# Graph attention with a routed feed-forward layer: the order of the gate's operations on VectorE and of its transposes on TensorE

**Profile.** How to read it: one execution, slowest core, us unless ns; L and a number is a source line. 1 busy time by engine, 2 the same in 40 slices (tenths; PEclk the granted TensorE clock), 3 DMA queues, 4 the chain that set the end, 5 groups by cost and what they waited for, 6 DMA issues and landing times. The chain is left out here.

```text
span 681.4 us, 16076 instructions
## 1 busy us (share of the span) xinstructions
PE 603.5 (89%) x4170; PEld 497.9 (73%) x4170; DVE 512.5 (75%) x2132; ACT 461.0 (68%) x972; POOL 404.7 (59%) x553
## 2 busy tenths in 40 slices
PE   3879999999999999999999761499999999999993
PEld 2657777777777777777777540399999999899993
DVE  4688999999999999999999736356565655555651
ACT  1559999999999999999999851354545454535350
POOL 5132776767676767677676555035656565555566
PEclk9989999999999999999999976699999999999997
DMA  5531312121212213131210012213232333232320
GB/s 144 149 84 33 91 52 87 57 83 60 81 62 60 83 48 91 53 91 53 87 56 25 26 33 64 64 42 84 75 83 78 81 79 79 71 80 73 81 57 29
DMA packets 66346, 47.84 MB, mean 70 GB/s; under 512 B 9144, under 2 KB 60856, under 8 KB 66259
## 3 DMA queue, kind: packets, MB, share of 16 engines
q1 hardware_dynamic: 56626, 29.15, 16.1%
q0 software_dynamic: 8480, 17.13, 7.9%
q10 hardware_dynamic: 1152, 0.54, 0.3%
HBM read 29.13 MB, written 18.17 MB: 69 GB/s over the span
## 5 line engine op out<-in xcount | busy, mean ns | idle before, releaser
L424 POOL DMA_INDIRECT rows<-rowb,desti x128 | 140.3, 1096 | 105.3 <-DVE desti L1096 74.0
L838 ACT ACTIVATE hT<-ps,b1f 128x512 f32<-128x512 f32 x136 | 92.2, 690 | 121.0 <-PE ps L571 120.3
L451 POOL DMA_INDIRECT out<-xb,desti x136 | 132.6, 975 | 49.7 <-issue 49.1
L690 PE MATMUL ps<-wd,hT 128*128 x1088 | 126.9, 275 | 0.0
L690 PEld LDWEIGHTS ps<-wd,hT 128*128 128x128 f32 x1088 | 124.2, 192 | 0.1
L569 PE MATMUL ps<-xT_hi,w_hi 128*128 128x512 f32 x264 | 115.0, 436 | 7.2 <-ACT xT_hi L778 3.0
L571 PE MATMUL ps<-xT_lo,w_hi 128*128 128x512 f32 x264 | 105.8, 401 | 0.0
L570 PE MATMUL ps<-xT_hi,w_lo 128*128 128x512 f32 x264 | 105.7, 400 | 0.0
L787 ACT ACTIVATE hT<-ps,b1f 128x512 f32<-128x512 f32 x128 | 81.1, 693 | 1.4 <-PE ps L571 0.9
L1193 DVE TENSOR_TENSOR xT_lo<-ps,xT_hi 128x512 fp32r<-128x512 f32 x34 | 23.5, 691 | 66.0 <-PE ps L658 58.4
L569 PEld LDWEIGHTS ps<-xT_hi,w_hi 128*128 128x128 f32 x264 | 50.8, 192 | 23.5 <-issue 6.0
(11 more groups left out here) (147 smaller groups left out, 1345.1 us busy)
## 6 DMA issues: line engine op xcount, KB each, us to landing
rowb<-rows SPq DMA_DIRECT2D x132, 66.0 KB
xb<-x SPq DMA_DIRECT2D x32, 256.0 KB, 2.9
adjb<-adj SPq DMA_DIRECT2D x32, 256.0 KB, 3.3
out<-xb,desti POOLq DMA_INDIRECT x136, 2.3
rows<-rowb,desti POOLq DMA_INDIRECT x128, 2.3
bd<-L_ffn_bd SPq DMA_DIRECT2D x1, 512.0 KB, 5.6
rows<-padrow ACTq DMA_DIRECT2D x4, 66.0 KB, 1.8
rows<-padrow SPq DMA_DIRECT2D x4, 66.0 KB, 2.0
```

The lines of the kernel that those rows point to most:

```text
L424: nc.gpsimd.indirect_dma_start(rows[:, :], bass.IndirectOffsetOnAxis(desti[:, g.ring, b:b + 1], 0), rowb[:, g.ring, b, :], None, bounds_ch ...
L451: nc.gpsimd.indirect_dma_start(out_rows[:, :], bass.IndirectOffsetOnAxis(ctok[:, q.ring, b:b + 1], 0), cout[:, q.ring, b, :], None, bounds ...
L690: m = nc.tensor.matmul(bank(B_Y + q.two)[:, b, :], chT[:, q.two, h, b * P:(b + 1) * P], wd[:, bass.ds(w * (NCH * C) + h * C, C)], start=(h ...
L838: nc.scalar.activation(chT[:, q.two, h, :], ps[:, B_CHID + h, :], ACT.Gelu, bias=b1f[:, h:h + 1]).then_inc(C_["hid"], 1)
```

**Old kernel.**

| what | value |
|---|---|
| median of three runs | 682.2 us (681.0 to 683.38) |
| the profiled execution, its own time | 683.18 us |
| its span | 681.4 us |
| busy over the span: PE, DVE, ACT, POOL | 603.5, 512.5, 461.0, 404.7 us |
| busy in 120 to 180 us (graph stage): PE, DVE, ACT, POOL | 57.5, 58.1, 56.2, 42.2 of 60 us |
| graph stage, steady slots | from about 60 to about 360 us |
| the normalisation `xn` (L1014) of two slots six apart | starts at 204.29 and 273.78 us |
| second stage | from about 420 us |

**Task.**

```python
# graph layer, f = layernorm(x)
h = f @ W
logits = (h @ a_1).T + h @ a_2 + (h @ a_12) @ h.T
e = where(adj > 0, leaky_relu(logits, 0.2), -9e15)
x = x + elu(f @ W_1 + (softmax(e) @ f) @ W_2)
# feed-forward layer, xf = layernorm(x)
H = gelu(xf @ W1 + b1)                 # 128 -> 512
probs = softmax(H @ Wg + bg)           # 512 -> 8, the gate
assign = argmax(probs)
out = x + probs[assign] * (H @ Wd[assign] + bd[assign])
```

**Modification.** On TensorE the gate's transposes move from between `t_g` and chunks 2 and 3 to ahead of chunk 0. On VectorE the gate's seven steps start two operations earlier and are spread out between the aggregation, the two halves of the statistics (which is split for this), the maximum, the second aggregation and the mask. What is computed stays the same.

```diff
@@ TensorE, slot @@
                 t_pT(t)
+                t_gate(t)
                 t_hid(t, (0,))
                 t_hid(t, (1,))
                 t_g(t)
-                t_gate(t)
                 t_hid(t, (2, 3))
@@ VectorE @@
-            def d_stats(t):
+            def d_stats(t, tiles=range(TPG)):
                 g = back(t, 0, NG)
                 if g is None:
                     return
-                x_ready(g)
-                after(dve, S["var_eps"], g, 2)
-                for b in range(TPG):
+                if tiles[0] == 0:
+                    x_ready(g)
+                    after(dve, S["var_eps"], g, 2)
+                for b in tiles:
                     m = V.bn_stats(bn[:, g.two, b, :], xb[:, g.ring, b, :])
-                m.then_inc(S["bn_ok"], 1)
+                if tiles[-1] == TPG - 1:
+                    m.then_inc(S["bn_ok"], 1)
@@ VectorE, slot @@
                 d_leaky(t)
+                d_gate(t, 0)
                 d_aggr2(t)
+                d_gate(t, 1)
                 if not filling:
-                    d_stats(t)
-                d_gate(t, 0)
+                    d_stats(t, (0, 1))
+                d_gate(t, 2)
+                if not filling:
+                    d_stats(t, (2, 3))
+                d_gate(t, 3)
+                d_max(t)
+                d_gate(t, 4)
                 if not filling:
                     d_aggr(t)
-                d_gate(t, 1)
-                d_max(t)
-                d_gate(t, 2)
+                d_gate(t, 5)
                 d_mask(t)
-                d_gate(t, 3)
-                d_gate(t, 4)
-                d_gate(t, 5)
                 d_gate(t, 6)
```

**Outcome.** Run time stayed within half a per cent, up by 0.35%.

The changed kernel took 684.68 us (median of 13 runs, 682.45 to 686.57) against 682.17 us of the kernel before (13 runs, 681.0 to 683.38): a ratio of 1.0035, 95% interval 1.0024 to 1.0045. It is slower by 2.5 us, where 11 had been forecast.

The account below looks back on a forecast made before the run. Two chains, over GpSimd and over ScalarE, close each graph-stage slot of about 11.6 us. Net 0.2 to 0.55 us, likeliest 0.4, over 31 slots adds 6 to 17 us, likeliest 12: 693 us forecast, between 680 and 701.

Parts of the forecast that it names:

- the net cost of a slot: Graph stage, each slot with both gate and first layer: 0.2 to 0.55 us slower net, likeliest 0.4, over 31 slots.
- what the load waits for: ScalarE's Gelu table load waits for chunk 0's matmul on TensorE, which page 5 gives 4.2 of 7.5 us idle.
- the rival: Gelu table load held by the copy ahead, not chunk 0; transposes free, VectorE saves some 0.2 us a slot: 676 us; faster 0.17.
- the term that enters: Four transposes, 0.60 us on TensorE ahead of chunk 0, add about 0.6 us to the ScalarE chain in each slot.
- the part that comes back: Later VectorE operations meet GpSimd's wide one less, and small slack in other slots takes some, leaving 0.2 to 0.55 us net.
- what the weaving is worth: On VectorE, gaps between dependent gate operations save 0.4 to 0.5 us a slot; at most a tenth or two comes back.
- 31 equal slots: Slots holding both gate and first layer, each charged the same net cost: 6 to 17 us in all, likeliest 12.

**Why the prediction was right in its direction and wrong in its size.**

The prediction said 693 us (680 to 701) with slower at 0.73; measured were 684.68 us. Slower was right, and 684.68 us lie inside the range, but the forecast effect of 11 us was more than four times the measured 2.5 us. The step that failed is the net cost of a slot: 0.6 us in, a little back, 0.2 to 0.55 us net and likeliest 0.4, times 31 slots. (Its own sum, 682.2 + 12, gives 694 and not 693.) The 23 steady slots came out at -0.28 us in all, and what the kernel lost it lost in the drain. That the time lies inside the range is no support for the sum, since the range began below the time of the kernel before.

- **The main cause of the outcome.** The four gate transposes ahead of chunk 0 hold up ScalarE's Gelu table load, which waits for chunk 0. In the steady slots two collisions between VectorE and GpSimd fall away at the same time and pay it back (11.64 us a slot against 11.65). In the drain there is nothing to pay with: its last four slots took 44.86 us against 42.35. With the old TensorE order in the drain alone they took 42.36 us, and the time from the first Gelu load to the end of the launch went back from 634.71 to 632.72 us, where the kernel before has 632.73.
- **Right: what the load waits for.** It was read from an idle time of 7.5 us, 4.2 of it on chunk 0's matmul, and a gap of 0.12 us. Afterwards every steady slot showed 0.57 us of wait of the load on chunk 0 and 0.57 us of VectorE's sum on the gate's exponential. With the transposes one chunk later both waits went, and slots took 11.53 us. So the rival, that the copy ahead of the load holds it and the transposes cost nothing (676 us), was wrong. The Trainium skill, "ScalarE: Activation LUTs", section "What ACT_TABLE_LOAD costs", gives about 1283 ns for a load; the trace has 1283 ns. The two loads are 2.57 us of this chain. In that section the Trainium skill adds about 1380 ns of drain, the engine's own, to every switch of tables; the trace shows no such wait behind the load, whose Gelu starts 0.02 us after its end (282.06 to 282.08).
- **Mis-sized: the term that enters.** "About 0.6 us enter the ScalarE chain in each slot" was the busy time of the transposes. On the path, from VectorE's product `pr` (the softmax's, ahead of chunk 0) to the load, it was 2.84 - 2.39 = 0.45 us, because chunk 0's first matmul started 0.39 us after the transposes had started, before they had ended.
- **Mis-sized: the part that comes back.** The prediction named the mechanism (a later VectorE meets GpSimd's wide operation less) but gave it 0.05 to 0.4 us, most likely 0.2. It gave 0.40 us: the small product `pos` of the rank went from 0.57 to 0.18 us. With GpSimd's operation made narrow, so that it meets nothing, the kernel before gained 6.7 us, while the changed kernel's stretch from first to last Gelu load stayed at 358.46 against 358.50 us. The Trainium skill, "SBUF — State Buffer", section "Who interferes with whom", says that a VectorE instruction with two SBUF inputs contends with a GpSimd one that reads SBUF, and that the later one is blocked until the first is done. The trace agrees for this pair: `pos` has two SBUF inputs, started 0.08 us after the wide operation and ended 0.03 us after it.
- **Right in part: what the weaving is worth.** Of the spreading of the gate's steps over VectorE's slot the prediction said "at most a tenth or two of a microsecond comes back", since VectorE waits for GpSimd anyway. For VectorE's own time that holds: with the gate's operations as dense as before and only the mask and the maximum swapped, slots took the same 11.64 us as with the weaving. But the weaving also moved the mask away from a short addition of GpSimd (4 elements per partition). With the transposes moved and VectorE in its old order that addition took 0.616 us on average in place of 0.217, GpSimd's wide operation came 0.40 us later and met `pos` again (0.49 us in place of 0.18), slots took 11.96 us, and the ratio was 1.0111; the swap of mask and maximum brought 11.64 us and 1.0012. So beside the moved transposes the weaving was worth 0.32 us in each steady slot, through the one operation that it displaced. By the section "Who interferes with whom" of the Trainium skill ("SBUF — State Buffer"), `tensor_scalar` can enter a 2-port mode that contends with GpSimd; the mask is a `tensor_scalar`, though no run here shows its mode. In the slot at 202.42 us the addition ended at 203.11, 0.22 us, its own duration, after the mask's end at 202.89: it looks as if it ran behind the whole mask, although its recorded start lies 0.05 us ahead of the mask's.
- **Wrong: the slot that was compared.** The sum started from slots of 11.58 us. The kernel before had 6 of 23 steady slots in which the addition took 0.68 to 0.69 us, and its mean was 11.65 us.
- **Not seen: that the drain is a case of its own.** The prediction counted 31 equal slots. The 23 steady ones gave -0.28 us, the first four +0.53 and the last four +2.51, of which 0.76 us come back behind the last load. With no dip of the clock the last four grew by 0.36 to 0.44 us each, near the 0.4 us that the prediction gave to every slot.

Open: when TensorE's clock falls early in the drain. All eight kernels show it at half around the last Gelu load; early in the drain, 0.4 to 1.2 us after the same 2.27 us of idle time had ended, it also fell in four kernels (the change, the swap of mask and maximum, the transposes behind chunk 0, and the change with GpSimd's wide operation narrow) and in none of the other four. Up to 0.85 of the 2.51 us go with it, and how often it falls in executions that were not profiled isn't known. The weaving without the moved transposes wasn't tried.

**What to carry to other kernels.**

When two engines whose operations can lengthen each other's, here VectorE and GpSimd, are both near the closing chain of a slot, look at the durations of small operations, not only at waits: the same instruction at 0.2 us in one slot and 0.6 us in another is a collision, and it hides in busy time. Moving work ahead of an operation costs what it adds between two points of the chain, not its busy time; ask then what the delay makes overlap or stop overlapping. One collision can bring the next: an engine that is held up once starts its next operation beside another one. And sum fill, steady slots and drain apart: an order that is free in the steady state can cost in the drain, and there it can be chosen separately.

**What the runs showed of the hardware.**

- An operation of GpSimd over 4 elements per partition took 0.22 us alone and 0.50 to 0.76 us beside a VectorE `tensor_scalar` of 512 elements from int32 to bf16. Starting 0.05 us ahead of it did not protect it: at 202.42 with the mask at 202.47 it took 0.69 us, at 283.93 with the mask at 283.99 it took 0.22.
- Which outcome occurs repeats: 0 or 23 of 23 steady slots in six of the kernels, 6 and 19 of 23 in the other two.
- A small VectorE product took 0.18 us alone and 0.57 us when it started just behind a GpSimd operation of 0.62 us.
- At the same place early in the drain, with 2.27 us of idle time ahead in all eight kernels, TensorE's granted clock fell to half (1.2 GHz) in the profiles of four and stayed at 1.00 in the other four; at half, matmuls of 0.40 us took 0.63 us.
